# Two row scatters of a graph and mixture-of-experts layer, placed two gather groups earlier in GpSimd's queue

## The chip, the cores and the metric

The kernel runs on one core of one Trainium2 chip. The metric is the device time of one execution in microseconds (us). Engines are TensorE (PE), VectorE (DVE), ScalarE (ACT), GpSimd (POOL) and SyncE (SP); SP only issues DMA, and POOL issues the indirect ones.

## What is computed

A graph convolution is added to the rows, then a mixture of eight experts, of which each row takes its two best.

```
x = x + segment_sum((layernorm(x) @ Wn)[src] * w[:, None], dst) + bias     # 3125 nodes, 53125 edges, 256 features
xf = layernorm(x)
top_w, top_i = top_k(xf @ Wg + bg, 2);  top_w = softmax(top_w)
for e in range(8):
    out += w_dense[:, e:e+1] * (gelu(xf @ W1[e] + b1[e]) @ W2[e] + b2[e])  # 256 -> 1024 -> 256
x = x + out
```

Edges come sorted by `dst`, so the sums of the first nodes are complete before those of the later ones.

## The kernel before

**Edges.** The 53125 edges are 104 groups of 512, four gathers of 128 rows each. POOL issues the gathers (`gather_groups`, L667) from `xn_d` in HBM into a ring of eight groups in `G`; a gather waits only for its place in the ring (`main.used`). PE multiplies each group with a 128x48 window matrix (`group`, L916, 16 matmul records for a group: eight products in two passes), and DVE adds the result to `acc`. PE waits for each group's gathers (`main.gathered`).

**Chunks and sets.** The 25 blocks of 125 nodes are eight chunks of 4, 3, 4, 2, 4, 3, 4 and 1 blocks (`CHUNK_BLOCKS`), numbered 0 to 7 here as in the code; two chunks are a set. When a chunk's sums are complete PE applies `Wn` and the gate, DVE picks the experts and counts places (`place_rows`, L1335), and signals `ch.pos` (L1371). Then POOL scatters the chunk's rows to their experts' places in `y_d`, two scatters for a block (`send`, L679). So chunk 3 (second chunk of the second set) has 4 scatters and chunk 5 (second chunk of the third set) has 6.

**Tiles.** Experts work on tiles of 256 rows of `y_d`. The first three sets have one tile for each expert, numbered v = 0 to 23; tile v is worked on in visit v, by PE, ACT and DVE together (hidden layer L1044, output L1059, splitting of values into high and low parts L794 and L1272). SP loads a tile (`load_tile`, L507, into the single buffer `yg`), and PE transposes tile v+1 in the middle of visit v (L1030). Tiles 8 and 16 are the first of a new set: SP may load them only when all rows of the set are sent (`rows_sent`), that is after chunk 3's and chunk 5's scatters have landed. A second phase of tiles, whose number depends on the data, follows visit 23; there POOL adds results to the output.

**Order.** Gather groups are laid beside the visits: `PAIRS_AT` gives pairs of groups for each visit. Group 62 is PE's first in visit 7 and stands before the transposition of tile 8, group 63 after it. Groups 84 and 85 are of visit 13, 86 and 87 of visit 14. Group 88 is PE's first in visit 15 and stands before the transposition of tile 16, group 89 after it. Groups 90 and 91 are of visit 16. POOL's queue is strictly in program order: L712 to L718 issue all gathers up to `SEND_AT[c]` and then `send(c)`, which waits for `ch.pos`. Chunk c's logits and places are computed in visit `RANK_AT`: visit 6 for chunk 3, visit 14 for chunk 5.

```
SEND_AT += [min(2 * HEAD_U[v] + n, NG) for v, n in zip(RANK_AT, (8, 5, 8, 4, NG, NG))]
for c, a, z in zip(CHUNKS, [0] + SEND_AT, SEND_AT):
    gather_groups(a, z)
    ...
    send(c)
```

For the eight chunks this gives `SEND_AT` = 32, 34, 60, 65, 84, 90, 104, 104: the number of groups gathered before each send.

Of the kernel before, what the change touches and what calls it, by code (L numbers as in the profile page):

```python
# [84 lines left out]
def gnn_moe_layer(nc, x, src, dst, edge_w, w_gnn, b_gnn, w_gate, b_gate, w1, b1, w2, b2, out):  # L85
# [28 lines left out]
    NG = -(-E // GE)  # L114
# [35 lines left out]
    def pairs_beside(c):  # L150
        return c.blocks + 1 if c.index < L0 - 1 else 1
# [7 lines left out]
    HEAD_U = [U0 + sum(PAIRS_AT[:v]) for v in range(NV + 1)]  # L159
    assert HEAD_U[NV] == NP  # L160
    LINEAR_AT = {v: CHUNKS[L0 + n] for n, v in enumerate((3, 5, 10, 13, 20, 21))}
    RANK_AT = {v + 1: c for v, c in LINEAR_AT.items()}
# [1 line left out]
        assert HEAD_U[v] >= COMPLETE[c.index]  # L164

    SEND_AT = [2 * (COMPLETE[0] + pairs_beside(CHUNKS[0]) + 2), 2 * (U0 + 1)]
    SEND_AT += [min(2 * HEAD_U[v] + n, NG) for v, n in zip(RANK_AT, (8, 5, 8, 4, NG, NG))]
    assert sorted(SEND_AT) == SEND_AT and SEND_AT[-1] == NG
    FILL_AT = ([1 + e for e in range(X)], [9 + e // 2 for e in range(X)])

# [1469 lines left out]
```

## Time and profile before

| what | value |
|---|---|
| time, median of 3 runs (lowest to highest) | 900.51 us (893.99 to 902.76) |
| the profiled execution: own time, span of the core | 891.33 us, 889.6 us |
| granted TensorE clock, mean | 0.942 of full speed |
| PE busy | 716.7 us (81%) |
| GpSimd busy | 605.5 us (68%) |
| VectorE, ScalarE busy | 486.4 us (55%), 347.0 us (39%) |
| gathers L667 | 416, 1029 ns each |
| scatters L679 | 50, 1313 ns each |

The profile is of one execution. Times in a timeline are us from the start of the span; a bracket at a row's end is the idle time of that engine before the row and what ended it. A wait names the engine or the DMA that came last. A DMA's row is its issue, and the data lands later. The granted clock is a share of full speed: 1.0 is 2.4 GHz and 0.5 is 1.2 GHz.

### The profile page before, as it was taken

What the parts mean: (1) busy time and instruction counts of PE and PEld (TensorE: products, weight loads), DVE (VectorE), ACT (ScalarE), POOL (GpSimd) and SP (SyncE); (2) the same over time, 40 slices, a digit from 0 to 9 for tenths busy, and PEclk for the clock granted to TensorE, in tenths of its full rate; (3) what the DMA queues carried; (4) which work ended last, traced back from release to release, by engine and by line L of the source; (5) the groups of instructions that cost most, each with busy time, mean ns of one, the idle gap of its engine ahead of it and who ended that gap; (6) DMA issues with size and microseconds to landing.
All of it is one profiled execution on the core that took longest, in us unless ns stands there. A gap on an engine that the chain in (4) does not pass through costs nothing. (4 is left out here: it accounts for less than half of the span.)

```text
span 889.6 us, 15451 instructions
## 1 busy us (share of the span) xinstructions
PE 716.7 (81%) x5265; PEld 703.1 (79%) x5265; DVE 486.4 (55%) x1333; ACT 347.0 (39%) x629; POOL 605.5 (68%) x607
## 2 busy tenths in 40 slices
PE   1067669787199998988899999999999876898891
PEld 0067668686199998978899999989998876898890
DVE  5514212344235477584247867844556877667760
ACT  4312000101024455344244653635546552567770
POOL 6377777777677777777777787777788737023553
PEclk9999999997589999798899999999999999899996
DMA  7897864796468888793888799677767964647742
GB/s 202 260 356 214 226 198 116 203 276 188 123 189 254 246 248 255 203 284 109 230 246 291 227 278 306 192 200 233 254 206 199 269 195 124 210 125 226 201 81 40
DMA packets 121216, 188.68 MB, mean 212 GB/s; under 512 B 20636, under 2 KB 93467, under 8 KB 121008
## 3 DMA queue, kind: packets, MB, share of 16 engines
q0 software_dynamic: 34464, 69.14, 28.2%
q1 hardware_dynamic: 54796, 67.56, 25.8%
q10 hardware_dynamic: 31876, 50.97, 18.3%
q8 instruction: 43, 0.70, 0.3%
q14 instruction: 37, 0.30, 0.1%
HBM read 134.54 MB, written 52.98 MB: 211 GB/s over the span
## 5 line engine op out<-in xcount | busy, mean ns | idle before, releaser
L667 POOL DMA_INDIRECT G<-xn_d,src_t x416 | 427.9, 1029 | 143.5 <-issue 116.4
L916 PE MATMUL ps_agg<-S,G 128*128 128x48 f32 x1664 | 252.4, 317 | 55.6 <-DMA G<-xn_d,src_t 54.9
L916 PEld LDWEIGHTS ps_agg<-S,G 128*128 128x128 f32 x1664 | 249.8, 237 | 59.4 <-issue 51.7
L836 ACT ACTIVATE hf<-ps_h,b_t 128x256 f32<-128x256 f32 x264 | 110.4, 469 | 241.7 <-PE ps_h L1044 230.1
L1044 PE MATMUL ps_h<-y_hi,w_hi 128*128 128x256 f32 x528 | 153.6, 291 | 18.6 <-DVE w_lo L1272 8.0
L1044 PE MATMUL ps_h<-y_hi,w_lo 128*128 128x256 f32 x528 | 150.1, 284 | 0.0
L1044 PE MATMUL ps_h<-y_lo,w_hi 128*128 128x256 f32 x528 | 149.5, 283 | 0.0
L1491 DVE TENSOR_TENSOR h_lo<-hf,h_hi 128x512 fp32r<-128x512 f32 x132 | 90.6, 693 | 91.9 <-ACT h_hi L839 87.0
L1240 DVE TENSOR_TENSOR S<-iota_w,rel_t 128x192 f32<-128x192 f32 x104 | 36.9, 360 | 179.2 <-PE ps_agg L916 173.3
L1272 DVE TENSOR_TENSOR w_lo<-w_raw,w_hi 128x1024 fp32r<-128x1024 f32 x104 | 124.7, 1222 | 7.0 <-ACT w_hi L794 7.0
L794 ACT ACTIVATE w_hi<-w_raw 128x1024 fp32r<-128x1024 f32 x104 | 102.0, 1047 | 56.5 <-PE ps_agg L916 49.8
L1059 PE MATMUL ps_o<-w_hi,h_hi 128*128 128x256 f32 x528 | 118.7, 308 | 5.2 <-DVE ost L1495 5.2
L1044 PEld LDWEIGHTS ps_h<-y_hi,w_hi 128*128 128x128 f32 x528 | 101.8, 193 | 20.8 <-issue 15.3
L1059 PE MATMUL ps_o<-w_lo,h_hi 128*128 128x256 f32 x528 | 110.9, 293 | 0.0
L1059 PE MATMUL ps_o<-w_hi,h_lo 128*128 128x256 f32 x528 | 109.8, 291 | 0.0
L1044 PEld LDWEIGHTS ps_h<-y_lo,w_hi 128*128 128x128 f32 x528 | 101.9, 193 | 0.2
L1044 PEld LDWEIGHTS ps_h<-y_hi,w_lo 128*128 128x128 f32 x528 | 101.6, 192 | 0.0
L1059 PEld LDWEIGHTS ps_o<-w_hi,h_hi 128*128 128x128 f32 x528 | 86.7, 203 | 5.5 <-DVE ost L1495 5.5
L1059 PEld LDWEIGHTS ps_o<-w_lo,h_hi 128*128 128x128 f32 x528 | 87.0, 202 | 0.0
L1059 PEld LDWEIGHTS ps_o<-w_hi,h_lo 128*128 128x128 f32 x528 | 86.3, 201 | 0.0
L839 ACT ACTIVATE h_hi<-hf 128x512 fp32r<-128x512 f32 x132 | 83.4, 632 | 4.2
L679 POOL DMA_INDIRECT y_d<-yr,pos_i x50 | 65.7, 1313 | 23.2 <-issue 14.0
(197 smaller groups left out, 612.3 us busy)
## 6 DMA issues: line engine op xcount, KB each, us to landing
w_raw<-in_L_ffn_W ACTq DMA_DIRECT2D x48, 1024.0 KB, 6.2
y_d<-fill SPq DMA_DIRECT2D x30, 388.5 KB, 5.8
yg<-y_d SPq DMA_DIRECT2D x35, 259.0 KB
y_d<-fill SPq DMA_DIRECT2D x32, 259.0 KB
G<-xn_d,src_t POOLq DMA_INDIRECT x416, 2.9
y_d<-fill SPq DMA_DIRECT2D x48, 129.5 KB, 3.0
w_raw<-in_L_ffn_W SPq DMA_DIRECT2D x4, 1024.0 KB, 9.3
r_d<-ost SPq DMA_DIRECT2D x12, 256.0 KB, 6.8
```

Source lines behind the costliest of these rows:

```text
L667: pool.indirect_dma_start(G[:, k, :], None, xn_d, bass.IndirectOffsetOnAxis(src_t[:, n, c:c + 1], 0)).then_inc(main.gathered[n % NR], 16)
L679: pool.indirect_dma_start(y_d, bass.IndirectOffsetOnAxis(pos_i[:, j, c.a + b:c.a + b + 1], 0), yr[:, c.index % 2, b, :], None).then_inc(ch ...
L794: nc.scalar.activation(hi, raw, ACT.Copy).then_inc(done, 1)
L836: nc.scalar.activation(hf[:, j % 2, m, :], ps_h[:, j % 2, m * T:(m + 1) * T], ACT.Gelu, bias=b1_t[:, e * KH + c:e * KH + c + 1]).then_inc( ...
L839: nc.scalar.activation(h_hi[:, 2 * j:2 * j + 2, :], hf[:, j % 2, :, :], ACT.Copy).then_inc(q.h_hi, 1)
L916: return nc.tensor.matmul(ps_agg[:, k // GT % 2, m * WIN:(m + 1) * WIN], G[:, k, m * 128:(m + 1) * 128], S[:, k, :], start=start, stop=stop)
L1044: last = nc.tensor.matmul(ps_h[:, j % 2, m2_ * T:(m2_ + 1) * T], a[:, m, c * 128:(c + 1) * 128], b[:, m, :], start=(n == 0), stop=(n == le ...
L1059: last = nc.tensor.matmul(ps_o[:, h * D:(h + 1) * D], a[:, c, h * 128:(h + 1) * 128], b[:, c, :], start=(c == 0 and n == 0 and h == 0), st ...
L1240: return mark(V.tensor_tensor(S[:, n % NR * GT:(n % NR + 1) * GT, :], iota_w[:, 0:WIN].unsqueeze(1).to_broadcast(shape), rel_t[:, n, :].un ...
L1272: V.tensor_tensor(lo, raw, hi.bitcast(f32), ALU.subtract).then_inc(done, 1)
L1491: V.tensor_tensor(h_lo[:, js, :], hf[:, j % 2, :, :], h_hi[:, js, :].bitcast(f32), ALU.subtract).then_inc(q.h_split, 1)
```

## The change

Two numbers of the table are lowered by two: chunk 3 is sent after group 62 in place of group 64 (`SEND_AT` 63 for 65), and chunk 5 after group 87 in place of group 89 (88 for 90).

```diff
-    SEND_AT += [min(2 * HEAD_U[v] + n, NG) for v, n in zip(RANK_AT, (8, 5, 8, 4, NG, NG))]
+    SEND_AT += [min(2 * HEAD_U[v] + n, NG) for v, n in zip(RANK_AT, (8, 3, 8, 2, NG, NG))]
```

Only GpSimd's queue differs; the queues of PE, DVE, ACT and SP are the same row for row. The first piece is GpSimd's queue around chunk 3. L679 x8 is chunk 2's send, L679 x4 chunk 3's and the last L679 x8 chunk 4's; L667 are the gathers between them, four for a group.

```order
 L679 DMA y_d<-yr,pos_i 26880x259 x8
-L667 DMA G<-xn_d,src_t 128x256 x20
+L667 DMA G<-xn_d,src_t 128x256 x12
 L679 DMA y_d<-yr,pos_i 26880x259 x4
-L667 DMA G<-xn_d,src_t 128x256 x76
+L667 DMA G<-xn_d,src_t 128x256 x84
```

Chunk 3's four scatters moved ahead of the eight gathers of groups 63 and 64. The second piece is the same queue around chunk 5, whose send is L679 x6; L694 are the gathers of kept results ahead of the last sends.

```order
-L667 DMA G<-xn_d,src_t 128x256 x24
+L667 DMA G<-xn_d,src_t 128x256 x16
 L679 DMA y_d<-yr,pos_i 26880x259 x6
-L667 DMA G<-xn_d,src_t 128x256 x56
+L667 DMA G<-xn_d,src_t 128x256 x64
 L694 DMA G<-r_d,kept_i 125x256 x26
```

Chunk 5's six scatters moved ahead of the eight gathers of groups 88 and 89.

## Rows read from the trace of the kernel before

**Rows 1.** The page's first part: busy us, share of the span, instructions.

```profile
PE 716.7 (81%) x5265; PEld 703.1 (79%) x5265; DVE 486.4 (55%) x1333; ACT 347.0 (39%) x629; POOL 605.5 (68%) x607
```

**Rows 2.** List of waits: who waited for whom, us in total, times, longest.

```profile
PE ps_agg L916 <- DMA G<-xn_d,src_t: 54.9, 19, 14.6
...
PE ps_y L1030 <- DMA yg<-y_d: 28.1, 5, 18.0
```

**Rows 3.** POOL's timeline around chunk 3's send: start, duration, engine, line.

```profile
403.56 0.94 POOL L667 DMA_INDIRECT G<-xn_d,src_t  x1 [0.30 <-issue]
...
413.85 1.58 POOL L679 DMA_INDIRECT y_d<-yr,pos_i  x1 [0.30 <-issue]
...
419.00 1.18 POOL L679 DMA_INDIRECT y_d<-yr,pos_i  x1 [0.31 <-issue]
420.48 0.99 POOL L667 DMA_INDIRECT G<-xn_d,src_t  x1 [0.30 <-issue]
```

**Rows 4.** DVE's timeline: its last instruction before chunk 3's signal to POOL.

```profile
395.59 0.16 DVE L1370 TENSOR_SCALAR yr<-th 125x2 f32<-125x2 f32 x1
```

**Rows 5.** SP's queue: the store before tile 8's load, and that load.

```profile
413.25 0.37 SPq L525 DMA_DIRECT2D r_d<-ost  x1
423.19 0.38 SPq L507 DMA_DIRECT2D yg<-y_d  x1
```

**Rows 6.** PE's timeline around tile 8: group 62, the transposition, products of L1059.

```profile
417.95 1.88 PE L916 MATMUL ps_agg<-S,G 128*128 128x48 f32 x16
...
426.60 1.12 PE L1030 MATMUL ps_y<-ident,yg 128*128 128x128 f32 x4 [6.77 <-DMA yg<-y_d]
...
428.37 0.63 PE L1059 MATMUL ps_o<-w_hi,h_lo 128*128 128x256 f32 x2
...
430.92 0.41 PE L1059 MATMUL ps_o<-w_hi,h_lo 128*128 128x256 f32 x2
```

**Rows 7.** POOL's timeline: chunk 4's first scatter, the last gather of group 84.

```profile
522.88 1.44 POOL L679 DMA_INDIRECT y_d<-yr,pos_i  x1 [0.30 <-issue]
...
540.06 1.43 POOL L667 DMA_INDIRECT G<-xn_d,src_t  x1 [0.30 <-issue]
```

**Rows 8.** PE's timeline: group 84.

```profile
548.22 1.96 PE L916 MATMUL ps_agg<-S,G 128*128 128x48 f32 x16 [1.48 <-DMA G<-xn_d,src_t]
```

**Rows 9.** ACT's queue: a load of expert weights, 1 MB.

```profile
538.51 0.37 ACTq L375 DMA_DIRECT2D w_raw<-in_L_ffn_W  x1
```

**Rows 10.** Stretch by engine: PE, PEld, DVE, ACT, POOL busy, clock, DMA share, GB/s.

```profile
544.00:548.00 4.00, 2.74 (x24) 2.53 (x22) 2.42 (x6) 3.91 (x9) 3.08 (x4) 1.00 1.10 370
```

**Rows 11.** L667's summary, gathers from start of issue to landing.

```profile
DMA to landing us min/median/max: 2.7/2.9/7.9
```

**Rows 12.** POOL's timeline around chunk 5's send, through the last gather of group 90.

```profile
557.63 1.89 POOL L667 DMA_INDIRECT G<-xn_d,src_t  x1 [0.30 <-issue]
...
571.23 1.20 POOL L679 DMA_INDIRECT y_d<-yr,pos_i  x1 [2.79 <-DVEq L1371]
...
581.78 0.99 POOL L667 DMA_INDIRECT G<-xn_d,src_t  x1 [0.30 <-issue]
...
585.59 0.99 POOL L667 DMA_INDIRECT G<-xn_d,src_t  x1 [0.30 <-PE ps_agg L916]
```

**Rows 13.** PE's timeline: group 88, tile 16, group 90.

```profile
584.76 1.88 PE L916 MATMUL ps_agg<-S,G 128*128 128x48 f32 x16
...
588.07 1.12 PE L1030 MATMUL ps_y<-ident,yg 128*128 128x128 f32 x4 [1.44 <-DMA yg<-y_d]
...
603.19 1.88 PE L916 MATMUL ps_agg<-S,G 128*128 128x48 f32 x16
```

**Rows 14.** POOL's timeline: the last scatter of chunk 7.

```profile
718.03 1.97 POOL L679 DMA_INDIRECT y_d<-yr,pos_i  x1 [0.30 <-issue]
```

**Rows 15.** SP's queue: the store before tile 24's load, and that load.

```profile
730.27 0.38 SPq L525 DMA_DIRECT2D r_d<-ost  x1
730.83 0.40 SPq L507 DMA_DIRECT2D yg<-y_d  x1
```

## The prediction

> **What bounds the kernel now.** I read the busy times first. TensorE (PE) is busy 81% of the span and GpSimd (POOL) 68% [rows 1]. These are means: POOL has issued its last gather well before the end, and while the gathers run its queue is as full as PE's, since one gather takes 0.94 us and 0.30 us pass before the next [rows 3]. So two queues run side by side, and the question at each place is which of them is behind. The list of waits, read second, shows where PE is held by POOL: 54.9 us for gathers in 19 waits and 28.1 us for tiles in 5 [rows 2]. Timelines, read third, date these. The two tile waits that bear on the change are 6.77 us ahead of tile 8 [rows 6] and 1.44 us ahead of tile 16 [rows 13]. Between them lies one wait for a gather, 1.48 us ahead of group 84 [rows 8]. The reader should keep those three in order: tile 8 at 426.6, group 84 at 548.2, tile 16 at 588.1.
>
> **The change, part by part.** Nothing is added or removed. Eight gathers and four scatters change places, and later eight gathers and six scatters. A gather's step in the queue is 0.94 + 0.30 = 1.25 us, seen also from 403.56 to 413.85: eight gathers in 10.3 us [rows 3].
>
> *Chunk 3.* Its places are ready at about 395.8 [rows 4], but its first scatter starts at 413.85. Sent eight gathers earlier it starts at 403.56, 10.3 us earlier, and waits for nothing. SP loads tile 8 at 423.19 once the scatters have landed; its entry before that, the store, is at 413.25 [rows 5], so SP would be free and the load would go out at about 413.6. The load took from 423.19 to 426.60, 3.4 us, so the tile lands at about 417. PE needs it after group 62, at 417.95 + 1.88 = 419.8 [rows 5, 6]. The 6.77 us go. The wait also cost clock: the products after it take 0.63 us at 428.37 and 0.41 at 430.92 [rows 6], so from 426.6 to some 430.9 PE did half of its work per time, worth 2.1 us. PE gains **8.9 us** there. The price: groups 63 and 64 are gathered 4 scatters later, 420.48 - 413.85 = 6.6 us [rows 3], and from group 65 POOL is where it was. PE takes group 63 after tile 8, so it has landed: about 415 for its last issue plus 2.9 for landing [rows 11], against 421 at the earliest.
>
> *What becomes of the 8.9 us.* POOL is not made faster. It issues the last gather of group 84 at 540.06 as before [rows 7], because its queue from 420 to 540 is unchanged, and chunk 4's send in it starts with 0.30 us of idle time and so waits for no one [rows 7]. PE, 8.9 us ahead, comes to group 84 at 548.22 - 1.48 - 8.9 = 537.8, before that gather is even issued. There the gain is cut to what the landing allows. The gather landed 8.2 us after its issue in this trace (540.06 to 548.22) [rows 7, 8], at the edge of the 2.7 to 7.9 of other gathers, the median being 2.9 [rows 11]. It was late beside a 1 MB weight load issued at 538.51 [rows 9], with DMA at its full share in the last four us [rows 10]. PE's own progress triggers that load; with PE ahead it comes some 7 us earlier and is mostly over. So I take 4 us for the landing, nearer the median than the slow end. Group 84 starts at 544.1 and the gain kept is 548.2 - 544.1 = **4.1 us**. Its bounds are 8.2 (nothing is kept) and 2.7 (5.5 us kept).
>
> The Trainium skill ("DMA: Bandwidth & Descriptors", the section on the anatomy of one DMA from GpSimd) fits such a DMA by 2.0 us plus its bytes over 436 GB/s. For the 131 KB of a gather that is an estimate of 2.3 us; the gain kept would be 5.9 us. The 8.2 us here disagree, the median of 2.9 nearly agrees.
>
> *Chunk 5.* Here the scatters cannot start earlier. POOL already waits 2.79 us for DVE before the first scatter at 571.23 [rows 12]: the places are computed in visit 14 by PE, ACT and DVE, and the change leaves that visit where it is. The eight gathers that stand ahead of the send now start at 557.63 [rows 12]. After the change POOL reaches the send at about 557.3 and sits until 571.2 - 4.1 = 567.1, some 9.8 us, with groups 88 and 89 queued behind it. From here on PE, DVE and POOL are all 4.1 us ahead of the old times, so I write the old times without it. The scatters run 571.2 to 581.8, then come group 88's gathers in the places that group 90's had, the last of them at 585.59 [rows 12]. With the same 4 us for landing group 88 is there at 589.6. PE wants it at 584.76 [rows 13] and waits 4.8 us. Group 88 stands ahead of tile 16, so the present wait of 1.44 us for that tile is swallowed. Net loss **3.4 us**; bounds, with 2.7 and 8.2 for the landing: 2.1 and 7.6.
>
> *After that.* POOL is 10.5 us later than before relative to the visits and PE 3.4, so POOL's lead shrinks by 7.1 us. Group 90 had its last gather issued at 585.59 and was used at 603.19, 17.6 us later [rows 12, 13]; 10.5 are left, more than any landing. At the queue's end chunk 7's last scatter, at 718.03, has 12.8 us until tile 24's load at 730.83 [rows 14, 15]. That load stands behind a store at 730.27, so the scatters do not set it [rows 15]. Less 7.1 that is 5.7 us, enough for the 2.0 us of the issue and a landing of about the median. I price this at nothing. If that cover fails, the price is the landing's excess, up to 4.5 us.
>
> **Sum.** -4.1 + 3.4 = -0.7 us on a span of 889.6, so 888.9, and 890.6 for the profiled execution's 891.33. That execution is the fast end of what was measured: the median of the three runs is 900.51. The forecast goes on the median: **899.8 us**.
>
> **Rivals.** *A, the likeliest: a wash.* Gain at tile 8, cut at group 84, lost at group 88. With the landings between 2.9 and some 6 us for both, -3.2 to +3 us. Chance 0.50.
>
> *B: gathers land near the floor.* With 2.7 at both places -5.5 + 2.1 = -3.4 us, 897.1. For it speaks the median, against it that both gathers follow a burst of scatters. The skill's fit of 2.3 us (same page and section) would give -5.9 + 1.7 = -4.2 as an estimate. Chance 0.20.
>
> *C, the other side: the wait for chunk 5's places decides.* If tile 8's gain does not reach group 84, because group 84 lands as late as before, only the loss is left: +2.1 to +7.6 us, with my 4 us +3.4, so 903.9. It decides when group 84 lands 7.5 us or more after its issue. Chance 0.18.
>
> *D: POOL's lateness comes out at the end.* Tile 24 and the kept results wait for a queue 10.5 us late: +3.4 and up to 4.5 more on top, or about the whole 10.5 us, 908 to 911. The lead of 10.5 us at group 90 speaks against it. Chance 0.07.
>
> *E: POOL was the brake all along and gets looser*, so that most of the 8.9 us stays: -6 to -9 us, 891.6 to 894.5. POOL's fixed queue up to 540 speaks against it. Chance 0.05.
>
> **How the numbers follow.** The medians of two kernels of this spread can be told apart from about 1%, 9 us. Faster by more than 1% is E's far end and chance of the draw: 0.05. Slower by more than 1% is D and the far end of C: 0.09. The rest, 0.86, is within 1%. A's own range on the median is 897 to 904. The cases B to C span 900.5 - 3.4 to 900.5 + 7.6; the median of three itself moves by a few us, with single runs from 893.99 to 902.76. So the range is 893 to 907.
>
> **What would show each step.** In the profile after: the first scatter of chunk 3 near 403.6, tile 8's load near 413.6 and no wait of PE ahead of it; a wait of PE ahead of group 84, perhaps also 83, of 5 to 8 us; POOL idle for 8 to 14 us with DVE's signal (L1371) as its releaser, ahead of chunk 5's first scatter; a new wait of PE ahead of group 88 of 3 to 9 us and none for tile 16. I am wrong if PE has no wait near group 84, if POOL's idle time ahead of chunk 5 stays under 5 us, or if waits for gathers appear after group 90.

## The result, and the profile after

The kernel got slower. Four runs of it lie between 905.16 and 907.86 us, the median being 905.44, against a median of 897.25 (887.49 to 902.76) for four runs of the kernel before on the same chip: a ratio of 1.0121 (95% interval 1.0081 to 1.0162). In a second comparison, with more runs, it was 900.95 against 893.88, a ratio of 1.0097 (1.0069 to 1.0124). The ratios here and below are estimates of their own and not the quotients of the two medians, which are 1.0091 and 1.0079 for these two; so the change costs 0.8 to 1.2%, or 7 to 11 us, and I call that about 1%. The forecast was 899.8 with 0.86 for "within 1%". The time fell inside the range of 893 to 907, but I had the change gain 0.7 us.

The page of the profiled execution after, its span and its first part:

```profile
span 903.9 us, 15451 instructions
PE 720.2 (80%) x5265; PEld 706.5 (78%) x5265; DVE 486.9 (54%) x1333; ACT 347.0 (38%) x629; POOL 605.7 (67%) x607
```

GpSimd does the same work in the same time as in [rows 1], and PE has 3.5 us more. So the span grew by idle time of PE for the most part, and by a lower granted clock (0.935 for 0.942), not by work. The list of waits of the kernel after (who waited for what, us in total, times, longest), to be read against [rows 2]:

```profile
PE ps_agg L916 <- DMA G<-xn_d,src_t: 69.8, 25, 13.9
...
PE ps_y L1030 <- DMA yg<-y_d: 18.3, 2, 17.8
...
POOL y_d L679 <- DVEq L1371: 14.4, 2, 11.9
```

The waits for tiles fell by 9.8 us and those for gathers rose by 14.9. The timelines say where. First PE around tile 8 and group 64 (start, duration, engine, line, and in brackets the idle time before):

```profile
419.89 1.88 PE L916 MATMUL ps_agg<-S,G 128*128 128x48 f32 x16
421.60 0.62 PE L1030 MATMUL ps_y<-ident,yg 128*128 128x128 f32 x4
...
435.25 1.88 PE L916 MATMUL ps_agg<-S,G 128*128 128x48 f32 x16
```

The transposition of tile 8 follows group 62 without a wait, and group 64 comes 15.4 us after group 62. In the kernel before it was 24.2 us, from 417.95 [rows 6] to this row of its PE timeline:

```profile
442.19 1.88 PE L916 MATMUL ps_agg<-S,G 128*128 128x48 f32 x16
```

So the 8.9 us of the prediction are there, clock included. That it is right to a tenth is luck: in the second profile of the kernel before, used below, it took 25.8 us from group 62 to group 64, and the gain is 10.5. The next rows are of the kernel after as well, PE at groups 82 and 84:

```profile
528.38 1.96 PE L916 MATMUL ps_agg<-S,G 128*128 128x48 f32 x16 [2.33 <-DMA G<-xn_d,src_t]
...
549.67 1.96 PE L916 MATMUL ps_agg<-S,G 128*128 128x48 f32 x16 [3.24 <-DMA G<-xn_d,src_t]
```

and its POOL queue, the last gather of group 84:

```profile
543.73 0.94 POOL L667 DMA_INDIRECT G<-xn_d,src_t  x1 [0.30 <-issue]
```

The lead is gone at group 84: 549.67, where the kernel before had 548.22 [rows 8]. From group 62 it is 129.8 us to group 84 here, and 130.3 before. The last part of the working is chunk 5. POOL's send and the last gather of group 88, after:

```profile
572.86 1.20 POOL L679 DMA_INDIRECT y_d<-yr,pos_i  x1 [11.87 <-DVEq L1371]
...
587.24 0.99 POOL L667 DMA_INDIRECT G<-xn_d,src_t  x1 [0.30 <-issue]
```

PE at group 88, tile 16 and group 89, after:

```profile
591.21 3.62 PE L916 MATMUL ps_agg<-S,G 128*128 128x48 f32 x16 [4.65 <-DMA G<-xn_d,src_t]
594.63 1.08 PE L1030 MATMUL ps_y<-ident,yg 128*128 128x128 f32 x4
...
600.04 1.88 PE L916 MATMUL ps_agg<-S,G 128*128 128x48 f32 x16
```

POOL sits for 11.87 us in front of the signal of chunk 5's places, PE then waits 4.65 us for group 88, and the wait for tile 16 is gone. Behind the wait group 88 takes 3.62 us, where it took 1.88 [rows 13]. The granted clock of the stretch from 575 to 600 is 0.80 after and was 0.93 before (third number from the end; the first row is of the kernel after):

```profile
575.00:600.00 25.00, 19.57 (x134) 19.19 (x133) 12.69 (x22) 7.96 (x15) 19.61 (x18) 0.80 0.64 174
...
575.00:600.00 25.00, 22.79 (x180) 22.46 (x180) 12.55 (x23) 7.16 (x16) 19.52 (x19) 0.93 0.65 182
```

Where group 88 itself runs, the granted clock is 0.50 here (591.2 to 594.8) and 1.00 in the kernel before (584.7 to 586.7). From the first scatter of chunk 5 to PE's group 89 it is 27.2 us, against 21.6 before (571.23 [rows 12] to 592.87).

### The profile page after: what moved, and what is told of

Same layout as the page of the kernel before. It is cut to its first block and busy times, and to the rows that moved or that the text cites. A ratio compares the mean times of both kernels' runs of the same rounds, so it can differ in the third digit from the quotient of the medians.

```text
span 903.9 us, 15451 instructions
## 1 busy us (share of the span) xinstructions
PE 720.2 (80%) x5265; PEld 706.5 (78%) x5265; DVE 486.9 (54%) x1333; ACT 347.0 (38%) x629; POOL 605.7 (67%) x607
## 5 line engine op out<-in xcount | busy, mean ns | idle before, releaser
L667 POOL DMA_INDIRECT G<-xn_d,src_t x416 | 428.2, 1029 | 143.9 <-issue 114.3
L836 ACT ACTIVATE hf<-ps_h,b_t 128x256 f32<-128x256 f32 x264 | 110.4, 469 | 242.7 <-PE ps_h L1044 232.3
L1044 PE MATMUL ps_h<-y_hi,w_hi 128*128 128x256 f32 x528 | 154.9, 293 | 20.2 <-DVE w_lo L1272 8.0
L1044 PE MATMUL ps_h<-y_hi,w_lo 128*128 128x256 f32 x528 | 151.2, 286 | 0.0
L1044 PE MATMUL ps_h<-y_lo,w_hi 128*128 128x256 f32 x528 | 150.7, 285 | 0.0
L1059 PE MATMUL ps_o<-w_hi,h_hi 128*128 128x256 f32 x528 | 118.5, 307 | 3.9 <-DVE ost L1495 3.9
L1044 PEld LDWEIGHTS ps_h<-y_hi,w_hi 128*128 128x128 f32 x528 | 103.0, 195 | 22.5 <-issue 15.3
L1059 PE MATMUL ps_o<-w_lo,h_hi 128*128 128x256 f32 x528 | 110.9, 293 | 0.0
L1059 PE MATMUL ps_o<-w_hi,h_lo 128*128 128x256 f32 x528 | 109.9, 291 | 0.0
L1044 PEld LDWEIGHTS ps_h<-y_lo,w_hi 128*128 128x128 f32 x528 | 103.0, 195 | 0.2
L1044 PEld LDWEIGHTS ps_h<-y_hi,w_lo 128*128 128x128 f32 x528 | 102.7, 195 | 0.0
L1059 PEld LDWEIGHTS ps_o<-w_hi,h_hi 128*128 128x128 f32 x528 | 86.5, 203 | 4.1 <-DVE ost L1495 4.1
L1059 PEld LDWEIGHTS ps_o<-w_lo,h_hi 128*128 128x128 f32 x528 | 86.8, 202 | 0.0
L1059 PEld LDWEIGHTS ps_o<-w_hi,h_lo 128*128 128x128 f32 x528 | 86.5, 201 | 0.0
L679 POOL DMA_INDIRECT y_d<-yr,pos_i x50 | 66.5, 1330 | 29.0 <-issue 14.6
## 6 DMA issues: line engine op xcount, KB each, us to landing
y_d<-fill SPq DMA_DIRECT2D x32, 259.0 KB, 10.8
```

The source lines that it names most:

```text
L667: pool.indirect_dma_start(G[:, k, :], None, xn_d, bass.IndirectOffsetOnAxis(src_t[:, n, c:c + 1], 0)).then_inc(main.gathered[n % NR], 16)
L679: pool.indirect_dma_start(y_d, bass.IndirectOffsetOnAxis(pos_i[:, j, c.a + b:c.a + b + 1], 0), yr[:, c.index % 2, b, :], None).then_inc(ch ...
L836: nc.scalar.activation(hf[:, j % 2, m, :], ps_h[:, j % 2, m * T:(m + 1) * T], ACT.Gelu, bias=b1_t[:, e * KH + c:e * KH + c + 1]).then_inc( ...
L1044: last = nc.tensor.matmul(ps_h[:, j % 2, m2_ * T:(m2_ + 1) * T], a[:, m, c * 128:(c + 1) * 128], b[:, m, :], start=(n == 0), stop=(n == le ...
L1059: last = nc.tensor.matmul(ps_o[:, h * D:(h + 1) * D], a[:, c, h * 128:(h + 1) * 128], b[:, c, :], start=(c == 0 and n == 0 and h == 0), st ...
```

## Reading one profile of each with care

One execution differs from the next, and two profiles of the same kernel show by how much. I took a second one of both kernels. The table gives five places in each profile of eight, all read from PE's and POOL's timelines, and the span. "First scatter" is chunk 5's; "PE after hf" is the first product of L1044 after PE's wait for `hf` (ACT, L836) near 730, below; the tile is the last one transposed.

| kernel | group 62 | first scatter | group 89 | PE after hf | last tile | span |
|---|---|---|---|---|---|---|
| before | 417.95 | 571.23 | 592.87 | 727.73 | 863.28 | 889.6 |
| before, again | 420.11 | 574.12 | 593.81 | 729.24 | 864.05 | 892.9 |
| after | 419.89 | 572.86 | 600.04 | 736.94 | 871.30 | 903.9 |
| after, again | 419.8 | 574.74 | 601.79 | 739.29 | 874.61 | 900.1 |
| chunk 3 alone | 419.53 | 574.27 | 596.56 | 730.70 | 866.64 | 893.7 |
| chunk 5 alone | 418.97 | 575.69 | 602.74 | 739.53 | 873.17 | 899.7 |
| chunk 5, one group | 421.51 | 576.70 | 599.11 | 736.22 | 872.28 | 905.0 |
| GpSimd late only | 419.51 | 574.35 | 596.90 | 734.87 | 869.26 | 894.9 |

Two things follow. The last stretch, from the last tile to the end, is 26.3 and 28.9 us in the two profiles of before and 32.6 and 25.5 in those of after. Of the 14.3 us between the first two spans, 6.3 are this stretch, and the change has no part in them that repeats. And POOL too was some 3.7 us late in the second profile of before: its last gather of group 84 is at 543.8 there, 540.06 in the first [rows 7], 543.73 after. So GpSimd's queue reaches group 84 when it did before, as predicted; only the execution differs.

## The experiments

Every kernel differs from the one before in one tuple of the line that the diff shows, except the one with the memsets; the diffs show the end of that line only, with ... for the rest. Each ratio is against the kernel before on the same chip, with its 95% interval.

### The change again

> The changed kernel as it is, beside the kernel before, for a second comparison and a second profile. Theory Q (queue): GpSimd sits at chunk 5's send and group 88 comes late; TensorE is 5 to 8 us later at group 92 than before, and the rest of the 14 us arises after tile 22. Theory R (the last phase): what arises there (6 us in the first pair of profiles) is how the adding scatters fall against the weight loads, and is not tied to the two sends; then it differs from profile to profile by several us. If the whole time is 8 to 16 us over before again, and the last phase again holds 6 of it, R is in doubt.

900.95 us (899.12 to 904.08, 6 runs) against 893.88; 1.0097 (1.0069 to 1.0124). The wait of PE for group 88 repeats, and the long last stretch doesn't:

```profile
574.74 1.20 POOL L679 DMA_INDIRECT y_d<-yr,pos_i  x1 [13.87 <-DVEq L1371]
...
593.73 3.62 PE L916 MATMUL ps_agg<-S,G 128*128 128x48 f32 x16 [5.34 <-DMA G<-xn_d,src_t]
```

The loss is real, 7 to 9 us here by the medians and by the ratio. Of the 14.3 us by which the first two profiles differed, the 6.3 of the last stretch were chance.

### Chunk 3's send alone

```diff
-    ... zip(RANK_AT, (8, 5, 8, 4, NG, NG))
+    ... zip(RANK_AT, (8, 3, 8, 4, NG, NG))
```

> Chunk 3's send two groups earlier, chunk 5's where it was. Theory Q: tile 8's wait is gone, the gain is used up again at group 84, and nothing is lost at chunk 5: 0 to 4 us faster than before, tile 16's wait at most 3 us. Rival S: it is the thinner lead of the gathers from group 63 to 83 that costs (more waits for gathers in visits 7 to 13); then this kernel alone is 6 to 14 us slower.

895.6 us (12 runs); 1.0024 (1.0002 to 1.0046). The half that was to gain 4.1 us, 0.46%, gains nothing. Its profile shows PE 7.3 us ahead at group 64 (434.90) and, at group 84, not ahead of the first profile of the kernel before:

```profile
549.19 3.62 PE L916 MATMUL ps_agg<-S,G 128*128 128x48 f32 x16 [4.02 <-DMA G<-xn_d,src_t]
552.61 1.08 PE L1030 MATMUL ps_y<-ident,yg 128*128 128x128 f32 x4
```

That group's last gather was issued at 543.12, so it took 6.1 us to its use. The summary of the gathers of this stretch (538 to 552) says the same:

```profile
DMA to landing us min/median/max: 5.0/5.2/6.1
```

The stretch ahead of that, by engine (PE, PEld, DVE, ACT, POOL busy, clock, DMA share, GB/s), shows the DMA engines full, and the one behind it a low clock. The last row is of the kernel before, for comparison:

```profile
540.00:550.00 10.00, 5.98 (x45) 5.78 (x44) 4.87 (x11) 4.21 (x9) 7.57 (x8) 0.90 1.03 318
550.00:560.00 10.00, 9.61 (x63) 9.26 (x63) 5.88 (x25) 4.01 (x7) 7.87 (x8) 0.76 0.61 201
...
550.00:560.00 10.00, 9.68 (x72) 9.45 (x71) 8.30 (x27) 6.64 (x11) 7.74 (x8) 0.83 0.67 228
```

PE was busy 60% of the ten microseconds ahead of group 84, then had 0.76 of full speed for ten more, where the two profiles of the kernel before had 0.83 and 1.00; group 84 took 3.62 us for the 1.96 of [rows 8]. From group 84 to the first scatter of chunk 5 it took 25.1 us, against 23.0 before (548.22 to 571.23). In this profile the clock took back what the landing had left of the gain; the second profile of the change shows the same (24.8 us), the first does not (23.2).

### Chunk 5's send alone

```diff
-    ... zip(RANK_AT, (8, 5, 8, 4, NG, NG))
+    ... zip(RANK_AT, (8, 5, 8, 2, NG, NG))
```

> Chunk 5's send two groups earlier, chunk 3's where it was. Theory Q: GpSimd sits some 12 to 14 us at the send, TensorE waits 4 to 7 us ahead of group 88, tile 16's wait is gone: 4 to 12 us slower than before. Rival S: 0, within 3 us.

900.83 us (6 runs); 1.0100 (1.0062 to 1.0138). The whole loss of the change is here, without chunk 3's half. Group 88 in its profile:

```profile
594.03 3.62 PE L916 MATMUL ps_agg<-S,G 128*128 128x48 f32 x16 [4.69 <-DMA G<-xn_d,src_t]
```

This also settles a rival of mine, that the loss comes from PE running so close behind POOL after chunk 3's half: here PE has no such lead, it waits 8.99 us for tile 8, and the loss is the same.

### Chunk 4's send later, with chunk 3's half

```diff
-    ... zip(RANK_AT, (8, 5, 8, 4, NG, NG))
+    ... zip(RANK_AT, (8, 3, 12, 4, NG, NG))
```

> Chunk 3 early as in the change, chunk 5 where it was before, and chunk 4's eight scatters (first chunk of the third set) four groups later, after group 87. Then they no longer stand between groups 83 and 84, and TensorE's lead of 8.9 us has nothing to wait for in visit 13. Theory Q: no wait ahead of group 84, group 90 reached 4 to 9 us earlier, 4 to 9 us faster than before. If the lead is cut by something else than chunk 4's scatters in the queue, it is as fast as chunk 3 alone.

892.05 us (12 runs); 0.9980 (0.9957 to 1.0004), where 4 to 9 us were expected. With chunk 4's eight scatters behind group 87, group 84 starts at 547.60 with no wait. But group 82 waits as it does after the change, and tile 16 waits longer, 2.69 us:

```profile
529.69 1.96 PE L916 MATMUL ps_agg<-S,G 128*128 128x48 f32 x16 [2.54 <-DMA G<-xn_d,src_t]
```

Taking away the scatters in front of group 84 turns +0.24% into -0.20%. So they seem to have cost something, but a difference of 0.4% is at the edge of what can be told apart, and it is less than half of the 8.9 us. The rest goes ahead of group 84 and behind it. Counted from group 62, PE is 5.0 to 6.6 us ahead of the two profiles of the kernel before at group 82, for POOL gives a group every 5 us and PE has caught up with it, and 3.4 to 4.3 us ahead at group 84. What goes between these two is clock: from 530 to 540, behind the wait, it was granted 0.66 in this run and 1.00 in both profiles of the kernel before.

### The kernel before as its own control

> The kernel before once more, for a second profile of it. Theory R (the last phase is a matter of how the adding scatters fall against the weight loads): from the transposition of the last tile to the end of the span 25 to 29 us, and the distance from group 86 to group 92 on TensorE 50 to 51 us as in the first profile (568.4 to 618.6).

894.7 us (8 runs) against 895.13; 1.0015 (0.9973 to 1.0056). The same kernel comes out 0.15% above itself by the ratio and 0.05% below by the medians. A difference of 0.2% says nothing here, and one of 0.4% is at the edge; the 1% of the change and of chunk 5's half are far outside.

### Chunk 5 earlier by one group only

```diff
-    ... zip(RANK_AT, (8, 5, 8, 4, NG, NG))
+    ... zip(RANK_AT, (8, 5, 8, 3, NG, NG))
```

> Chunk 5's send one group earlier in place of two (after group 88), chunk 3's where it was before. Theory W (what costs is that TensorE waits for a gather queued behind the send): group 88 is gathered ahead of the send, group 89 lands at about 590 and is wanted at 593, so TensorE waits for neither, and the loss to group 92 is 0 to 1 us; with GpSimd 5 us late at the end 0 to 2 us more; in all 0 to 3 us slower than before. Rival I (each us that GpSimd sits idle costs a us, since it is the bound up to there): GpSimd sits 7 to 8 us at the send, 5 more than before, and the kernel is 4 to 6 us slower.

897.42 us (12 runs) against 895.13; 1.0045 (1.0009 to 1.0081), while the medians are 0.26% apart. The profiled execution was one of the slowest of its kernel, above all in its last stretch, so I use its rows near chunk 5 only:

```profile
576.70 1.21 POOL L679 DMA_INDIRECT y_d<-yr,pos_i  x1 [6.75 <-DVEq L1371]
...
590.19 1.88 PE L916 MATMUL ps_agg<-S,G 128*128 128x48 f32 x16
594.21 1.09 PE L1030 MATMUL ps_y<-ident,yg 128*128 128x128 f32 x4 [2.13 <-DMA yg<-y_d]
```

POOL idles 6.75 us, and PE waits for no gather at group 88. First scatter to group 89 is 22.4 us; in the profiles whose order at chunk 5 is that of before (both of before, chunk 3 alone, GpSimd late) it is 19.7 to 22.6. So POOL's idle time isn't lost microsecond for microsecond; PE loses only what goes beyond its cover. The time still rose by 0.3 to 0.4%, and the interval alone would allow either of the accounts in the expectation. What is left without a gather wait is the next experiment's subject.

### GpSimd late, and nothing else

```diff
+    LATE = 28
 ...
+                        if n == 92 and c == 0:
+                            for _ in range(LATE):
+                                own(pool.memset(b1_in[:, :], 0.0))
                         pool.indirect_dma_start(G[:, k, :], None, xn_d,
```

The order of sends is that of the kernel before. POOL is kept busy for 7.1 us ahead of group 92 (594.80 to 601.94), behind chunk 5; 9 to 14 us were intended. Line numbers from L667 on are four higher in this kernel.

> The kernel before, with 28 small fills of a buffer that nothing uses any more on GpSimd ahead of group 92's gathers, so that GpSimd is some 9 to 14 us late from there on and chunk 5's send and groups 88 to 91 are untouched. Theory L (lateness at the end of GpSimd's queue costs by itself): chunk 6's send ends near 722, lies on the weight load of visit 22, that load lands 2 us later, and the distance between the transpositions of tiles 22 and 24 grows from 36 to 38 us: 1 to 4 us slower. Rival N (the cover holds, as the prediction had it): no difference, within 1.5 us.

896.73 us (12 runs) against 893.67; 1.0041 (1.0013 to 1.0068). No PE wait for gathers appears at group 88 or 90. The cost comes out some 140 us later. Here are four events of each of three kernels: chunk 6's first scatter, the load of 1 MB of expert weights (ACT's queue), ACT splitting those weights with its wait for them, and PE's wait for `hf`, which ACT makes only after the splitting. The kernel with the memsets:

```profile
709.84 1.20 POOL L683 DMA_INDIRECT y_d<-yr,pos_i  x1 [0.30 <-issue]
711.41 0.38 ACTq L376 DMA_DIRECT2D w_raw<-in_L_ffn_W  x1
732.09 2.00 ACT L798 ACTIVATE w_hi<-w_raw 128x1024 fp32r<-128x1024 f32 x2 [9.55 <-DMA w_raw<-in_L_ffn_W]
734.87 0.58 PE L1048 MATMUL ps_h<-y_hi,w_hi 128*128 128x256 f32 x1 [7.11 <-ACT hf L840]
```

The kernel after:

```profile
711.52 1.20 POOL L679 DMA_INDIRECT y_d<-yr,pos_i  x1 [0.30 <-issue]
714.67 0.37 ACTq L375 DMA_DIRECT2D w_raw<-in_L_ffn_W  x1
734.16 2.00 ACT L794 ACTIVATE w_hi<-w_raw 128x1024 fp32r<-128x1024 f32 x2 [8.37 <-DMA w_raw<-in_L_ffn_W]
736.94 0.58 PE L1044 MATMUL ps_h<-y_hi,w_hi 128*128 128x256 f32 x1 [5.91 <-ACT hf L836]
```

The kernel before:

```profile
700.75 1.48 POOL L679 DMA_INDIRECT y_d<-yr,pos_i  x1 [1.59 <-DVEq L1371]
707.18 0.37 ACTq L375 DMA_DIRECT2D w_raw<-in_L_ffn_W  x1
724.95 2.00 ACT L794 ACTIVATE w_hi<-w_raw 128x1024 fp32r<-128x1024 f32 x2 [6.66 <-DMA w_raw<-in_L_ffn_W]
727.73 0.51 PE L1044 MATMUL ps_h<-y_hi,w_hi 128*128 128x256 f32 x1 [4.34 <-ACT hf L836]
```

The chunk's scatters began 6.4 us ahead of the load before, 3.2 after and 1.6 with the memsets; from the load's issue to ACT's start it took 17.8, 19.5 and 20.7 us, and PE waited 4.34, 5.91 and 7.11 us. The later the scatters, the more of them lie beside the load: chunk 6's first scatter comes 10.8 us later after the change than before, and the load 7.5. Over all thirteen profiles the load took 15.2 to 18.5 us where the scatters began 6.2 us or more ahead of it (eight profiles, both of before among them) and 19.4 to 20.7 us where they began 3.2 us or less ahead (five: both of after, chunk 5 alone, chunk 5 by one group, and this one). From PE's group 89 to the product behind this wait it is 134.9 and 135.4 us in the two profiles of before and 136.9 and 137.5 in those of after, 138.0 here. The other three of the table agree: 134.1 with chunk 3 alone, whose POOL is not late, and 136.8 and 137.1 with chunk 5 alone and by one group. So lateness costs **about 2 us** after the change. With the memsets it is 2.5 to 3 of the 3.7 us of the ratio.

### Chunk 5 one group later

```diff
-    ... zip(RANK_AT, (8, 5, 8, 4, NG, NG))
+    ... zip(RANK_AT, (8, 5, 8, 5, NG, NG))
```

> Chunk 5's send one group later than before (after group 90), chunk 3's as before: GpSimd no longer waits for the places at all (2 to 3 us of idle time gone). Theory W (what TensorE waits for decides): the scatters end 2 to 3 us later, tile 16's load with them, its wait grows from 1.4 to about 4 us, 1 to 4 us slower. Rival I (GpSimd's idle time is what costs): 2 to 3 us faster.

894.74 us (12 runs); 0.9996 (0.9973 to 1.0020). Neither of the two expectations came. Moving the send the other way makes tile 16 wait, as it should, and the time stays:

```profile
592.46 1.11 PE L1030 MATMUL ps_y<-ident,yg 128*128 128x128 f32 x4 [4.49 <-DMA yg<-y_d]
```

If POOL's idle time were the price, this kernel, whose POOL idles 0.31 us there, would have been 2 to 3 us faster. It isn't by the ratio, though the interval still reaches to 2.4 us faster, so this run alone speaks against that rival and does not settle it. For chunk 5's place the kernel before stands at a flat bottom: a group later costs nothing measurable, a group earlier about 0.4%, two groups 1%.

### Chunk 4 two groups later

```diff
-    ... zip(RANK_AT, (8, 5, 8, 4, NG, NG))
+    ... zip(RANK_AT, (8, 5, 10, 4, NG, NG))
```

> The kernel before with chunk 4's send two groups later (after group 85), chunks 3 and 5 untouched. The wait ahead of group 84 (1.5 us, 1 to 4 us in the other profiles) is gone, and groups 86 and 87 have leads of 12 to 14 us to stand behind the scatters. 1 to 4 us faster than before if that wait is on the chain, 0 if the places of chunk 5 and tile 16 take it back.

892.22 us (12 runs); 0.9982 (0.9951 to 1.0014): no difference that can be told. Group 84 starts at 550.15 and its wait is gone, as expected; what that wait alone is worth lies within the noise.

### Chunks 2, 3 and 4 moved, chunk 5 left

```diff
-    ... zip(RANK_AT, (8, 5, 8, 4, NG, NG))
+    ... zip(RANK_AT, (10, 3, 12, 4, NG, NG))
```

> As the run with chunk 3 early and chunk 4 late, and chunk 2's eight scatters two groups later as well (after group 61), right ahead of group 62's gathers and chunk 3's send. Groups 60 and 61 then no longer stand behind them: the waits for gathers in visit 6 (4.4 us ahead of group 60 in the kernel before) are gone, tile 8 still does not wait. If TensorE's lead at group 64 is worth something at the end: 2 to 5 us faster than the run with chunk 4 late alone. If GpSimd's queue from group 62 to 84, which is as long as it was, takes any lead back: the same within 2 us.

891.04 us (12 runs) against 895.13; 0.9959 (0.9928 to 0.9991). That is about 2 us below the run with chunk 4 late, each against the kernel before on its own chip, which is within the noise. One expectation failed: tile 8 does wait, 5.58 us ahead of 418.56.

### The same with chunk 4 only two groups later

```diff
-    ... zip(RANK_AT, (8, 5, 8, 4, NG, NG))
+    ... zip(RANK_AT, (10, 3, 10, 4, NG, NG))
```

> Chunk 2 two groups later, chunk 3 two earlier, chunk 4 two later, chunk 5 as before. Chunk 4's scatters end two groups earlier than in the run with four, so groups 86 and 87 carry part of the queue and chunk 5's send is not pushed. Within 2 us of the run with chunk 4 four groups later, 3 to 5 us faster than before.

890.5 us (10 runs) against 893.67; 0.9952 (0.9925 to 0.9980). These last two orders are the only ones that beat the kernel before with an interval clear of 1, by 0.4 to 0.5%. They are two orders on two chips that agree, which carries more than either interval alone; the gain is still small beside the 0.15% of the control. Tile 8 comes at 418.00 here, 8.6 us earlier than in [rows 6], although it waits, and group 82 still waits for its gathers:

```profile
418.00 1.11 PE L1030 MATMUL ps_y<-ident,yg 128*128 128x128 f32 x4 [8.03 <-DMA yg<-y_d]
...
526.07 1.96 PE L916 MATMUL ps_agg<-S,G 128*128 128x48 f32 x16 [2.08 <-DMA G<-xn_d,src_t]
```

Again 8 us won near 420 become some 3 to 4 at the end.

## Why the prediction was wrong, step by step

Three terms failed: the landing ahead of group 84 was mis-sized, the clock behind the new waits had no term, and the lateness after chunk 5 was priced at nothing. The waits came where they were forecast, and one more ahead of group 82.

**Tile 8, 8.9 us: right (8.9 against the first profile of the kernel before, 10.5 against the second).** The first scatter of chunk 3 started at 406.40, the tile's load at 415.67 (behind SP's store at 415.19, 2 us later than in [rows 5]), no wait was left, and group 64 came 8.9 us sooner after group 62.

**The cut at group 84, 4.1 us kept: wrong in size, and nothing was left of it.** The mechanism is the one named: POOL's queue unchanged, PE held by group 84. The term that was mis-sized is the landing, taken as 4 us "nearer the median than the slow end". Measured from the last issue to PE's start it is 5.9 and 6.5 us in the two profiles of after (543.73 to 549.67 in the first), 6.1 with chunk 3 alone, against 8.2 and 7.5 in the two of before. The reason given for 4 us was that the weight load would come some 7 us earlier and be mostly over. It was issued at 538.22 after the change and at 542.25 in the second profile of before, whose POOL is where it is after: 4 us earlier, and the DMA engines were still full while the gathers landed. The stretch of after that answers to [rows 10]:

```profile
544.00:548.00 4.00, 2.43 (x21) 2.23 (x20) 2.73 (x6) 3.87 (x9) 3.09 (x4) 1.00 1.10 323
```

With these landings the gain would be 1 to 2 us. The step left out is the clock behind the new waits. In the prediction slow clock was counted where a wait went, and not where waits came; with chunk 3 alone, and in the second profile of after, it took 2 us from group 84 on, in the first profile of after nothing. The wait ahead of group 82, 2.3 to 2.8 us, was not foreseen either; it cannot change the sum, since PE is held at group 84 anyway. From group 62 to the first scatter of chunk 5 it is 153.3 and 154.0 us before, 153.0 and 154.9 after, 154.7 with chunk 3 alone: no gain, as the 1.0024 of that run says.

The Trainium skill ("DMA: Bandwidth & Descriptors", the section on the anatomy of one DMA from GpSimd), whose figures gave an estimate of 2.3 us for this landing, is farther off than the 4 us: 5.9 to 6.5 us were measured beside a weight load.

**Chunk 5, 3.4 us lost: the wait right, the loss too small.** POOL was to idle 9.8 us and idled 11.87 and 13.87. PE was to wait 4.8 us for group 88 and waited 4.65 and 5.34; the landing of 4 us was about right here (587.24 to 591.21, and 4.6 in the second profile). The wait for tile 16 was swallowed. But from the first scatter to group 89 it is 27.2 and 27.1 us after and 27.1 with chunk 5 alone, against 21.7 in the mean of the five other profiles of the table: **5.4 us** lost. (The two profiles of the kernel before are at 21.6 and 19.7, so against them alone it is 6.5; 1.4 us of what parts these two is again clock, granted 0.53 behind the wait for tile 16 in the first.) The difference is the clock again, for which the prediction had no term: group 88 took 3.62 us in place of 1.88 [rows 13], at 0.50 of full speed. 4.65 - 1.44 + 1.74 = 4.95 us, and half a microsecond more behind it. The bounds, 2.1 to 7.6, held it.

**After that, priced at nothing: wrong.** The covers I named did hold. Group 90's last gather was issued 12.8 us ahead of its use (597.60 to 610.36), where I had 10.5 left, because PE lost more than the 3.4 us. No wait for a gather follows, and tile 24's load (740.04) still comes behind a store (739.48). But lateness has another way to the end: chunk 6's scatters slid onto a weight load, ACT got the weights later, and PE waited for ACT. That is the 2 to 3 us that the run with the memsets shows in its profile. I had checked the queue's end and its gathers, the consumers of POOL, and not what else uses the DMA engines at the time to which the scatters moved.

**The sum, mended.** Nothing kept at chunk 3 (0, or +2.1 us by the median of the run of that half), +5.4 at chunk 5, +2 for lateness: 7.4 to 9.5 us on 893.9, or 0.8 to 1.1%, against ratios of 1.0 and 1.2% (medians 0.8 and 0.9%). The halves by themselves, +0.24% and +1.00%, add up to the whole.

**The rivals.** C has the outcome, "only the loss is left" and 903.9, but its condition was that group 84 lands 7.5 us or more after its issue, and PE started 5.9 and 6.5 us after it. The gain is lost at 6 us already once the clock is counted. D named the right cause, lateness, in the wrong places. A, with half the chance, counted no clock behind the waits; by the prediction's own terms its ends are -3.0 and +3.2 us, where it gives -3.2 and +3. B and E are refuted by chunk 3 alone.

**What the chances missed.** Each of three small terms was set at its favourable side: landing 4, clock 0, cover complete. The chances priced the landing, and gave the cover 0.07 (rival D); the clock behind a new wait stood in no rival.

## What to carry to other kernels

Time won on an engine at one place is worth what is left of it at the next place where another queue sets its pace; here 8.9 us won at 420 were 1.5 us or less at 549 (counted from group 62), because GpSimd issued a group every 5 us regardless. When a wait is moved or made, price the clock behind it as well as the wait: a wait of 4.65 us on PE cost about 2 us more in products at half speed (granted clock 0.50). And an instruction that waits in a strictly ordered DMA queue makes everything behind it late; look for what these later transfers will then lie beside, not only for who reads them.

## What the runs showed of the hardware that I had not expected

**The page's median landing is no constant.** The summary of the gathers (L667) of the kernel after reads

```profile
DMA to landing us min/median/max: 2.7/4.1/9.2
```

where [rows 11] has 2.7/2.9/7.9. It isn't what the change does to the queue: for the gathers from 0 to 300 us alone, which it doesn't touch, the kernel after has a median of 4.2 and the kernel before 2.9. In the ten profiles where I read it the median of all gathers is from 2.9 to 4.3 us; why it varies stays open. For group 84's last gather, behind scatters and beside a weight load, the time from issue to use was 5.9 to 8.2 us in all nine profiles in which PE waited for it. The row for this very place, 8.2 us in [rows 7, 8], was nearer to what came than the median of 2.9.

**A wait of the same length doesn't always cost clock.** PE ran group 84 in 1.96 us after a wait of 3.24 (the kernel after), and in 3.62 us after 4.02 (chunk 3 alone) and 3.19 (after, again). So two executions of one kernel, with the same wait, come out 1.7 us apart here.

**A 1 MB weight load takes longer with indirect scatters beside it.** The load took 15.2 to 18.5 us to its use with few scatters beside it and 19.4 to 20.7 with more, as above. That the scatters' packets are the cause is inferred from this order in the profiles; no run here took the scatters away.
